# Feed-forward rows of a decoder layer: x1 and x2 transposed in 32x32 blocks on VectorE and placed by DMA

## The diff under test

Block transposes on VectorE, placement by DMA.

For x1 and x2 of the rows with a chain beside them, VectorE transposes each 128x512 part in 32x32 blocks into `x1_blocks` (it shares its place with `x_h`), and sixteen transfers put the blocks where a full transpose has them, in `x_l`; ScalarE and VectorE then split from there instead of from PSUM. The chain's steps are moved: x1 blocks at f = 4, its parts at 7, scores at 8, softmax at 9, reading the memory two parts at a time at 10 and 11, statistics at 11, layer norm and x2's blocks at 12, x2's parts at the end of the row. TensorE has no transposes of x1 and x2 there, and the last `down` is in one piece. The sum of x2 and the bias goes from GpSimd to VectorE, at f = 2 of the row.

```diff
         self.x_tok, self.x_raw = sb("x_tok", [P, NC, D]), sb("x_raw", [P, NK, S])
+        with nc.sbuf_tensor("x1_blocks", [P, P // Q, NK, NC, Q], F32) as self.x1_blocks:
+            pass
         self.x_h, self.x_l = sb("x_h", [P, NK, S], F32R), sb("x_l", [P, NK, S], F32R)
...
+    def place(self, sp, landed):
+
+        for g in range(P // Q):
+            for j in range(P // Q):
+                src = self.x1_blocks[g * Q:(g + 1) * Q, j, :, :, :].rearrange("p k c t -> p (k c) t")
+                dst = self.x1_l[j * Q:(j + 1) * Q, :, :].bitcast(F32).rearrange("p k (c g t) -> p (k c) g t", c=NC, g=P // Q)
+                sp.dma_start(dst[:, :, g, :], src).then_inc(landed, 16)
+
+    def place_x1(self, sp, r):
+        sp.wait_ge(self.t1_done, NK * (r + 1))
+        self.place(sp, self.x1t_in)
+
+    def place_x2(self, sp, r):
+        sp.wait_ge(self.t2_done, NK * (r + 1))
+        self.place(sp, self.x2t_in)
...
+    def placed_hi(self, act, r, k):
+        act.wait_ge(self.x1t_in, 16 * 16 * r)
+        self.nc.scalar.activation(self.x1_h[:, k, :], self.x1_l[:, k, :].bitcast(F32), ACT.Copy).then_inc(self.t1_hi, 1)
+
+    def placed_x2_hi(self, act, r, k):
+        act.wait_ge(self.x2t_in, 16 * 16 * r)
+        self.nc.scalar.activation(self.x2_h[:, k, :], self.x1_l[:, k, :].bitcast(F32), ACT.Copy).then_inc(self.t2_hi, 1)
...
+    def block_x1(self, dve, r):
+        dve.wait_ge(self.x1_in, 16 * (r + 1))
+        dve.wait_ge(self.t2_lo, NK * r)
+        self.blocks(self.t1_done)
+
+    def blocks(self, done):
+        for c in range(NC):
+            self.nc.vector.transpose(self.x1_blocks[:, :, :, c, :].rearrange("p j k t -> p k j t"),
+                                     self.x1[:, c, :].rearrange("p (k j t) -> p k j t", k=NK, j=P // Q)).then_inc(done, 1)
+
+    def block_x2(self, dve, r):
+        dve.wait_ge(self.x2_done, r + 1)
+        dve.wait_ge(self.sct_done, r + 1)
+        self.blocks(self.t2_done)
+
+    def placed_lo(self, dve, r, k):
+        dve.wait_ge(self.t1_hi, NK * r + k + 1)
+        self.sub(self.x1_l[:, k, :], self.x1_l[:, k, :].bitcast(F32), self.x1_h[:, k, :]).then_inc(self.t1_lo, 1)
+
+    def placed_x2_lo(self, dve, r, k):
+        dve.wait_ge(self.t2_hi, NK * r + k + 1)
+        self.sub(self.x2_l[:, k, :], self.x1_l[:, k, :].bitcast(F32), self.x2_h[:, k, :]).then_inc(self.t2_lo, 1)
...
+                    memory.place_x1(sp, b + 1)
+                    if first_row(b):
                         tail.load_codes(sp, 3)
+                    memory.place_x2(sp, b + 1)
...
-                    if first_row(b) and f == 5:
+                    if first_row(b) and f == 8:
                         pe.wait_ge(tail.l_read, 2)
-                    if 5 <= f < 7:
-                        memory.transpose_x1(pe, b + 1, 2 * (f - 5))
-                        memory.transpose_x1(pe, b + 1, 2 * (f - 5) + 1)
-                    if f == 7:
+                    if f == 8:
                         memory.scores(pe, b + 1)
-                    if 9 <= f < 13:
-                        memory.read_memory(pe, b + 1, f - 9)
+                    if 10 <= f < 12:
+                        memory.read_memory(pe, b + 1, 2 * (f - 10))
+                        memory.read_memory(pe, b + 1, 2 * (f - 10) + 1)
                 for f in range(HEAD, NF) if ffn else ():
-                    if xattn and f == 8:
+                    if xattn and f == 9:
                         memory.transpose_scores(pe, b + 1)
-                    if xattn and f == 9:
+                    if xattn and f == 10:
                         memory.transpose_probs(pe, b + 1)
...
-                for k in range(NK):
-                    if ffn and xattn:
-                        memory.transpose_x2(pe, b + 1, k)
-                        if k:
-                            down(b, NF - 1, ([0, 1], [2], [3])[k - 1])
-                    elif ffn:
-                        down_held(b, k)
...
-                    if 5 <= f < 7:
-                        memory.x1_hi(act, r, 2 * (f - 5))
-                        memory.x1_hi(act, r, 2 * (f - 5) + 1)
                     if f == 6:
                         memory.context_hi(act, r)
                     if f == 7:
+                        for k in range(NK):
+                            memory.placed_hi(act, r, k)
+                    if f == 8:
                         memory.read_scores(act, r)
-                    if f == 8:
+                    if f == 9:
                         memory.exponentials(act, r)
                         memory.probs_hi(act, r)
...
+                    if ffn:
+                        act.wait_ge(up_done, NF * (b + 1))
                     for k in range(NK if ffn else 0):
-                        memory.x2_hi(act, r, k)
+                        memory.placed_x2_hi(act, r, k)
...
+            def with_bias(b):
+
+                dve.wait_ge(memory.x2_done, b + 1)
+                dve.wait_ge(z_done, NC * b)
+                for c in range(NC):
+                    last = nc.vector.tensor_tensor(x2b[:, c, :], x1[:, c, :], bdn_s[:, :], ALU.add)
+                last.then_inc(x2b_done, 1)
...
-                    if 5 <= f < 7:
-                        memory.x1_lo(dve, r, 2 * (f - 5))
-                        memory.x1_lo(dve, r, 2 * (f - 5) + 1)
+                    if f == 4:
+                        memory.block_x1(dve, r)
                     if f == 6:
                         memory.context_lo(dve, r, mlink)
                     if f == 7:
+                        for k in range(NK):
+                            memory.placed_lo(dve, r, k)
+                    if f == 8:
                         memory.softmax_shift(dve, r, mlink)
-                    if f == 8:
+                    if f == 9:
                         memory.softmax_sum(dve, r)
                         memory.probs_lo(dve, r)
-                    if 9 <= f < 13:
-                        memory.add_memory(dve, r, f - 9)
-                    if f == 13:
+                    if 10 <= f < 12:
+                        memory.add_memory(dve, r, 2 * (f - 10))
+                        memory.add_memory(dve, r, 2 * (f - 10) + 1)
+                    if f == 11:
                         memory.statistics(dve, r, mlink)
-                    if f == 14:
+                    if f == 12:
                         dve.wait_ge(memory.lnrs_done, r + 1)
                         for c in range(NC):
                             last = nc.vector.tensor_scalar(x1[:, c, :], x1[:, c, :], memory.ln_mv[:, c, 0:1],
                                                            memory.ln_rs[:, c:c + 1], ALU.subtract, ALU.mult)
                         last.then_inc(memory.x2_done, 1)
+                        memory.block_x2(dve, r)
...
+                    if f == 2 and not first_row(b):
+                        with_bias(b)
...
                     for k in range(NK):
-                        memory.x2_lo(dve, r, k)
+                        memory.placed_x2_lo(dve, r, k)
...
-                if xattn:
-                    pool.wait_ge(memory.t2_done, NK * (b + 2))
-                    if ffn:
-                        pool.wait_ge(z_done, NC * (b + 1))
-                    else:
-                        pool.wait_ge(z_free[1], 16)
-                        pool.wait_ge(sh.x1_out, 16 * B)
+                if not ffn:
+                    pool.wait_ge(memory.t2_done, NK)
+                    pool.wait_ge(z_free[1], 16)
+                    pool.wait_ge(sh.x1_out, 16 * B)
                     for c in range(NC):
                         last = nc.gpsimd.tensor_tensor(x2b[:, c, :], x1[:, c, :], bdn_s[:, :], ALU.add)
                     last.then_inc(x2b_done, 1)
```

More of the change, by code:

```diff
@@ L42 @@
 R = 16
+Q = 32
 EPS = 1e-5
@@ L194, in __init__ @@
         self.x1 = sh.x_raw
-        self.x1_h, self.x1_l = sh.x_h, sh.x_l
+        self.x1_h, self.x1_l, self.x1_blocks = sh.x_h, sh.x_l, sh.x1_blocks
         self.x2_h, self.x2_l = x2_h, x2_l
@@ L210, in __init__ @@
         self.ln_nm, self.ln_nb = sb("m_nm", [P, NC]), sb("m_nb", [P, NC])
+        self.x1t_in, self.x2t_in = sem("m_x1t_in"), sem("m_x2t_in")
         (self.x1_in, self.ctx_in, self.t1_done, self.sct_done, self.sc_done, self.ta_done, self.rd_done, self.t2_done,
@@ L1614, in part @@
                     pe.wait_ge(tail.l_read, NT)
-                for k in range(NK):
-                    if ffn and xattn:
-                        memory.transpose_x2(pe, b + 1, k)
-                        if k:
-                            down(b, NF - 1, ([0, 1], [2], [3])[k - 1])
-                    elif ffn:
-                        down_held(b, k)
+                if ffn and xattn:
+                    down(b, NF - 1)
+                for k in range(NK if ffn and not xattn else 0):
+                    down_held(b, k)
                 if xattn:
```

## The computation

```python
x = _layernorm(x + attn(x))                    # x1: (8, 512, 512) f32
# cross attention over 64 memory tokens of each batch row
scores = einsum('bsd,bmd->bsm', x, memory_tokens) * scale
attn = softmax(where(memory_mask, scores, -1e30))
x = _layernorm(x + einsum('bsm,bmd->bsd', attn, memory_tokens))      # x2
# feed-forward, weights dequantised from 4 bit, with a rank-16 addition
y1 = x @ w_up + b_up + x @ w_up_lora_a @ w_up_lora_b
y2 = relu(y1) @ w_down + b_down + relu(y1) @ w_down_lora_a @ w_down_lora_b
x = _layernorm(x + y2)
```

## Where the time went without the edit

| | before |
|---|---|
| median of 3 runs | 1432.72 us |
| profiled execution, its time | 1435.66 us |
| its span | 1433.9 us |
| PE busy | 1392.0 us (97%) |
| DVE busy | 804.7 us (56%) |
| ACT busy | 473.8 us (33%) |
| POOL busy | 324.4 us (23%) |
| hardware DMA queue, packets | 59072, of them under 512 B 10048 |
| hardware DMA queue, share of 16 engines | 22.2% |
| mean granted clock | 0.989 |

### Profiler output for the unedited kernel

The page is one execution under the profiler, slowest core; times in us unless marked ns, Lnnn a source line. Parts: engine busy times, 40 slices in busy tenths (PEclk is TensorE's granted clock), DMA queues, the critical chain, the costliest instruction groups (busy, mean ns, idle before and its releaser), DMA issues.

```text
span 1433.9 us, 20050 instructions
## 1 busy us (share of the span) xinstructions
PE 1392.0 (97%) x7200; PEld 1144.4 (80%) x7200; DVE 804.7 (56%) x1483; ACT 473.8 (33%) x820; POOL 324.4 (23%) x300
## 2 busy tenths in 40 slices
PE   8999999999999999878999999999999999999998
PEld 6788888888888888657777888888888888888886
DVE  4779787878787878872333344353343343533413
ACT  4415161616252434424332323223223232222321
POOL 3233434434344343313112001011010010010200
PEclk9999999999999999989999999999999999999999
DMA  7012333242424241396202002001020020010000
GB/s 254 16 57 91 123 105 123 87 141 72 142 65 147 64 142 66 104 337 223 70 0 71 1 1 70 0 24 46 0 70 0 0 70 0 10 60 0 29 1 29
DMA packets 59107, 104.33 MB, mean 73 GB/s; under 512 B 10048, under 2 KB 10176, under 8 KB 59072
## 3 DMA queue, kind: packets, MB, share of 16 engines
q1 hardware_dynamic: 59072, 103.87, 22.2%
HBM read 72.40 MB, written 31.46 MB: 72 GB/s over the span
## 4 chain that ended last, share of the span: by engine, by line
PE 88%; DMA 3%; ACT 2%; DVE 2%; POOL 2%; issue 1%; SPq 1%; POOLq 0%; DVEq 0%
PE pup L1535 8%; PE pup L1537 8%; PE pup L1536 8%; PE pdn L1535 8%; PE pdn L1537 8%; PE pdn L1536 8%; PE acc L752 4%; PE pas L752 4%; PE acc L753 4%; PE acc L754 4%; PE pas L754 3%; PE pas L753 3%; PE psc L859 2%; PE pret L881 2%; PE pret L752 2%; PE pret L754 2%
## 5 line engine op out<-in xcount | busy, mean ns | idle before, releaser
L1699 DVE TENSOR_TENSOR hid_l<-hid,hid_h 128x512 fp32r<-128x512 f32 x120 | 89.0, 741 | 376.9 <-ACT hid_h L1641 376.7
L1640 ACT ACTIVATE hid<-pup,bup_s 128x512 f32<-128x512 f32 x128 | 88.3, 690 | 505.2 <-PE pup L1537 505.2
L1535 PE MATMUL pup<-x_h,w_h 128*128 128x512 f32 x512 | 204.3, 399 | 0.0
L1537 PE MATMUL pup<-x_l,w_h 128*128 128x512 f32 x512 | 202.1, 395 | 0.0
L1536 PE MATMUL pup<-x_h,w_l 128*128 128x512 f32 x512 | 200.6, 392 | 0.0
L1535 PE MATMUL pdn<-wd,hid_h 128*128 128x512 f32 x480 | 191.8, 400 | 2.7 <-POOL wd L598 2.7
L1537 PE MATMUL pdn<-wd,hid_h 128*128 128x512 f32 x480 | 189.1, 394 | 0.0
L1536 PE MATMUL pdn<-wd,hid_l 128*128 128x512 f32 x480 | 188.8, 393 | 0.0
L1537 PEld LDWEIGHTS pup<-x_l,w_h 128*128 128x128 f32 x512 | 96.8, 189 | 22.7
L1536 PEld LDWEIGHTS pup<-x_h,w_l 128*128 128x128 f32 x512 | 97.0, 189 | 21.2
L1194 DVE RECIPROCAL sc_T<-sc_T 128x512 f32<-128x512 f32 x32 | 107.1, 3346 | 11.1 <-ACT sc_T L1077 11.0
(11 more groups left out here) (218 smaller groups left out, 2644.2 us busy)
## 6 DMA issues: line engine op xcount, KB each, us to landing
w_scratch<-pc_hl SPq DMA_DIRECT2D x28, 512.0 KB, 3.6
x_tok<-in_x SPq DMA_DIRECT2D x8, 1024.0 KB, 5.3
x_scratch<-x_tok SPq DMA_DIRECT2D x8, 1024.0 KB, 10.7
x_raw<-x_scratch SPq DMA_DIRECT2D x8, 1024.0 KB, 5.6
out<-z_out SPq DMA_DIRECT2D x30, 256.0 KB, 2.0
pc_w<-in_ss SPq DMA_DIRECT2D x56, 128.0 KB, 3.0
pc_q<-in_qs SPq DMA_DIRECT2D x28, 256.0 KB, 2.8
x_raw<-in_xT SPq DMA_DIRECT2D x7, 1024.0 KB, 8.7
```

Of the source, the lines that this page charges most:

```text
L1535: nc.tensor.matmul(dst, lh, rh, start=first, stop=False)
L1537: return nc.tensor.matmul(dst, lh, rl, start=False, stop=last)
L1640: nc.scalar.activation(hid[:, f % 2, :], pup[f % 2][:, :], ACT.Relu, bias=bup_s[:, f:f + 1])
L1699: return nc.vector.tensor_tensor(dst, a, hi.bitcast(F32), ALU.subtract)
```

## Forecast, written ahead of the run

TensorE was taken to bound the feed-forward rows; removing transposes worth near 3.1 us from each of seven rows gives 21 to 22 us, with added DVE and DMA work off the path: 1411.5 us, range 1407 to 1450.

## Measured

New time over old: 0.994, so faster.

The changed kernel takes 1424.12 us (median of 6 runs, 1421.12 to 1427.38), the kernel before 1432.86 us beside it (1430.43 to 1434.48): ratio 0.994, 95% interval 0.9923 to 0.9958. It is 8.7 us faster, not the 21 that were forecast.

A forecast was written before the change was run, and what follows sets the result against it.

The forecast's parts named there:

- TensorE is the bound and a row shortens by what leaves its stream: Feed-forward rows: TensorE busy for all 96.40 us, DVE for 37.16; a row shortens by removed TensorE work unless a wait opens.
- the 32 transposes cost near 3.1 us a row: TensorE, each changed row: two groups of eight at 0.79 us and four of four at 0.35, 1.6 + 1.4, near 3.1 us.
- DVE's added work is off the path: VectorE: eight block transposes and four bias adds a row, estimated 8 us, on an engine idle most of the row.
- both placements just fit: DMA placements of x1 and x2: about 12.5 us each, fitting their rooms with one to two microseconds to spare.
- the rooms: Time for each placement: x2 14.2 us (18.3 less 2.8 and 1.3), x1 some 13.5 us between its blocks and the scores.
- The forecast rival: 128-byte transfers well over 1 us: at 18 us a placement TensorE waits about 8 us a row, near 1467 us; slower 0.25.
- two steps earlier with the change: VectorE's normalise, ending at 847.6 us before, comes two steps of 5.51 us earlier, counted as 11.0 us of x2's room.
- TensorE should see no new wait: TensorE in the changed rows: since both placements just fit, no new wait should offset the 3.1 us a row gained.
- seven rows change: 21 to 22 us: Whole kernel: near 3.1 us gained in each of seven changed rows, 21 to 22 us in all.

## Looking back

### Why the prediction was right in its rows and wrong in its sum

The prediction was 1411.5 us with a range from 1407 to 1450; 1424.12 lies inside the range, but the gain was 8.7 us where 21 were forecast. What follows speaks of row 0, the first feed-forward row, beside which the last four tiles of `down`'s weights are still being finished, and of rows 1 to 6, which have a memory chain beside them but no weight tiles.

**The main cause of the measured outcome.** The block transposes took 3.5 us of TensorE's stream out of each row, and in rows 1 to 6 that is all gain: 20.8 us in the traces. In row 0 the layer norm of x2, moved from f = 14 to f = 12, waits 13.5 us for a root of 1.02 us on GpSimd (of the variances that the norm divides by) that stands in program order behind the third of the late weight tiles. That tile's work waits for TensorE's product at f = 13. TensorE then waits 9.3 us for VectorE, and runs its next 12 products at half the clock. Row 0 grows from 89.6 to 101.3 us. With the root alone put ahead of the weight tile the kernel took 1410.86 us, 13.3 less; with the chain alone drawn together in the kernel before, and no block transposes or placements at all, it took 1442.88 us, 11.0 more than before.

**That TensorE is the bound and a row shortens by what leaves its stream: right.** Windows show 96.4 us a row before, 92.9 after, TensorE busy for all of both. With 24 of the 32 transposes left out of the kernel before it took 1414.41 us, 17.5 less; of these 16.5 are the rows' shorter streams (14.2 in rows 1 to 6, 2.3 in row 0).

**That the 32 transposes cost near 3.1 us a row: right.** With 24 left out a row was 2.3 us shorter, which makes 3.1 for 32. The whole change gained 3.5 a row, and the 0.4 beyond was not taken apart: it may be the switches to and from the groups of transposes, or the last `down` in one piece. The distance between starts, 0.79 us for eight and 0.35 for four, was the right thing to read; their recorded durations of 0.27 us each overlap.

**That DVE's added work is off the path: right for rows 1 to 6.** The four block transposes of one x1 or x2 take 2.49 us (2.8 was estimated), and VectorE's busy time rose by 6.3 us a row (8 was estimated). In row 0 they lie behind the late norm and make TensorE's wait 9.3 us instead of the 6.8 of the kernel with the chain alone.

**That both placements just fit: right, for rows 1 to 6.** The estimate was 12.5 us a placement, sixteen issues and a landing, from a context load of 512 pieces; the rooms were put at 14.2 us for x2 and 13.5 for x1 (1.5 us taken off the first, and all of the second, stand there without a row). In row 0's x2 placement the chain of work has the sixteen issues, one each 0.67 us, and the landing:

```profile
746.35 0.64 SPq L242
...
755.78 0.63 SPq L242
756.46 2.12 DMA x_l<-x_blocks
```

That is 12.2 us from 746.35 to 758.58. In row 2 the blocks of x2 are done at 936.84 and its ScalarE part starts at 949.08, after a wait of 0.78 for the DMA; those of x1 are done at 886.11 and taken at 899.44 without a wait. In rows 1 to 6 ScalarE waits once a row for x2's placement, at most 1.6 us, and TensorE never: it fits with little to spare. The forecast rival, transfers so slow that placements outlast their room, did not come about. In row 0 both placements land late because they start late: x1's costs TensorE the 3.3 us taken apart below, and ScalarE's step for the last weight tile stands behind x2's first parts, so that TensorE waits 3.6 us for that tile where it waited 2.7 before.

**The step that failed: "two steps earlier with the change", and from it "TensorE should see no new wait" and "seven rows change: 21 to 22 us".** It let the layer norm move two steps ahead with VectorE's program and took all seven rows to be like the one whose rows were read. The norm's other input, the root, comes from GpSimd, and the diff leaves GpSimd's order in row 0 as it was. The trace before shows the norm of row 0 already waiting 2.2 us for the root, which began at 745.80. With the root where it was and the norm two steps of 5.5 us earlier, that wait comes to 13.2 us by the rows of before; 13.5 were measured. No wait was looked for in row 0, so the 11.7 us by which it grew were missing from the sum, and its 3.1 us of gain were counted. Of the 21.7 us that seven rows at 3.1 make, these two take 14.8; the rows 1 to 6 gained 20.8 where they were to gain 18.6, which gives back 2.2. That leaves the 9.1 us of the traces; the medians differ by 8.7.

**That the kernel with the root first, 1410.86 us, comes within a microsecond of the forecast 1411.5: in part luck.** The forecast had seven rows at 3.1 us, 21.7 in all. In that kernel the rows 1 to 6 gain 3.5 each, 21.1 in all, and row 0 gains nothing (90.04 us against 89.59).

**What makes up row 0's 11.7 us**, by the trace: 9.3 us of wait, 2.5 of slow clock (12 products in 5.29 us, at 0.23 apart they take 2.8), 3.3 for x1's parts, 0.9 more for the last weight tile (3.6 against 2.7), less 1.2 for x1's load, which TensorE no longer waits for, and less some 3.5 for the transposes; together 11.3.

The 3.3 us have two causes that end almost together. The load of x1 is issued in row 0 only when GpSimd has summed x2 and the bias; VectorE waits 3.3 us for it before its blocks, which run from 681.08 to 683.58. And SyncE, in whose program x1's placement stands behind the loads for the third late weight tile, has issued those only at 683.98:

```profile
681.74 2.24 SPq L607 DMA_DIRECT2D z_out<-in_ss  x2
684.02 11.14 SPq L242 DMA_DIRECT2D x_l<-x_blocks  x16
```

So the placement starts 0.44 us after the blocks but 0.04 us after SyncE came free, ScalarE's parts begin at 696.66, and the scores stand. With the root first it is the same (the blocks done at 686.38, SyncE free at 687.08, the placement at 687.12): TensorE waits 3.2 us, and row 0 takes 90.0 us, no less than before, since that wait and near 1.7 us of slower clock behind it use up what the transposes give. By these times an earlier load of x1 alone would hardly help; the placement would have to stand ahead of the weight tile's loads too. Neither was tried.

### What to carry to other kernels

When a step of a chain is moved ahead in the program order of some engines, look at every engine that feeds it, and at what stands before it in that engine's order: a 1 us operation left behind another wait held VectorE for 13.5 us and cost the kernel 11 to 13. The engine that issues the transfers has such an order too. Check the first and the last row of a loop in the trace by themselves, since what runs beside them differs, and read there how near each moved wait already is to being the last. TensorE transposes can be traded for VectorE blocks and small transfers where TensorE is the bound and there are some 13 us between producer and user.

### What the runs showed of the hardware

- A 128x512 f32 pass of 32x32 block transposes, with strided reading and writing, takes VectorE 0.68 us (56 of them in 34.8 us), as long as its add of that size at 0.68. The Trainium skill, VectorE: DVE Perf Modes, section The three transpose paths, says that on VectorE a 128x128 transpose comes out as a 4x4 grid of 32x32 blocks, each transposed by itself. The kernel agrees: it needs sixteen transfers to put the blocks in their places.
- Small pieces between two places in SBUF. One placement of 128-byte pieces, in the DMA view of 885 to 905 us of the changed kernel:

```profile
DMA packets 8448, 1.05 MB, mean 52 GB/s; under 512 B 8448, under 2 KB 8448, under 8 KB 8448
...
q1 hardware_dynamic: 8448, 1.05, 30.3%
```

  0.303 of 16 engines for 20 us is 97 us for 8448 packets, 11.5 ns each. The 16 engines were not the limit of a placement: its issues, one each 0.67 us, took 10.1 of its 12.2 us. The Trainium skill, DMA: Bandwidth & Descriptors, section Why small descriptors are slow (HBM only), says that transfers within SBUF do not suffer the penalty of small descriptors. No run here moves the same data in larger pieces, so none shows whether that holds.
- TensorE's clock after a wait, in windows of 5 us of the changed kernel:

```profile
740.00:745.00 5.00, 0.00 (x0) 0.00 (x0) 3.08 (x6) 0.00 (x0) 1.85 (x2) 0.72 0.00 0
745.00:750.00 5.00, 3.05 (x7) 2.47 (x8) 2.50 (x5) 0.00 (x0) 0.00 (x0) 0.50 0.29 50
```

  TensorE stood from 737.65 to 746.95. The granted clock fell to 0.50 (1.2 of 2.4 GHz) meanwhile, and products went 0.43 us apart until 752.24, so the wait of 9.3 us cost 11.8. After the shorter waits in row 0, of 2.7 to 3.6 us, the clock fell in five of seven cases: to 0.89 and 0.77 in the two windows from 700 us with the root first (wait of 3.2 us), for one. It stayed at 1.00 in the changed kernel after 3.3 us (windows from 695 to 710 us) and with 24 transposes left out after 3.0 us (745 to 755). No run shows what decides between the two.
